# Causal mask of three diagonal tiles per chunk through spare rows of the low positions' product

### What is the reference?

```python
q, k = q + pe, k + pe
causal = jnp.tril(jnp.ones((T, T), dtype=bool))
scores = einsum('bhtd,bhsd->bhts', q, k) / sqrt(D)
scores = where(causal, scores, -inf)
probs = softmax(scores, axis=-1)
...
```

### What does the change do?

The diagonal pieces of the chunks 2 and 3, all but the narrowest of each (pieces 20, 21, 22 and 36, 37, 38), no longer have the bf16 product. The last product of these pieces has 116 rows instead of 68: the 48 new rows hold, on the query side, a mark (1.0) for each of 3 tiles x 16 queries, and on the key side -1e30 where the key's place is past that query's. GpSimd makes the marks at the start, ScalarE copies them into the query side at pieces 7 and 12, and GpSimd fills the key side with four operations of 64 partitions x 256 elements, behind its low parts of pieces 12, 13, 15 and 16. The index row no longer lies over a buffer of the probabilities. TensorE waits for the four fills before the marked pieces, and before the last product of every piece whose key tile is 8 or later; VectorE waits for the marks before it places the maxima of these chunks.

```diff
+GROUPS = QT - 1
+MARKED = ONES0 + QT + GROUPS * RUN
+MASKED_FROM = 2
+MASK_ROWS_AT = {12: 0, 13: 1, 15: 2, 16: 3}
+MARKS_AT = {7: 2, 12: 3}
...
-        key_index = over("key_index", [P, P], "probs", I32)
+        key_index = sb("key_index", [P, P], I32)
+        marks = sb("marks", [P, QT, P])
...
+            pool.memset(marks[:], 0.0).then_inc(S["marks_made"], 1)
...
+            pool.wait_ge(S["marks_made"], 1)
+            pool.affine_select(out=marks[:].rearrange("p r (h w) -> p r h w", w=RUN), in_=marks[:].rearrange("p r (h w) -> p r h w", w=RUN), compare_op=ALU.not_equal, fill=1.0,
+                               base=-(ONES0 + QT), pattern=[[-RUN, QT], [0, H], [-1, RUN]], channel_multiplier=1).then_inc(S["marks_made"], 1)
...
+            def mask_rows(b, n):
+                pool.wait_ge(S["probs_low_ready"], n + 1)
+                own = pos_lo[ONES0:P, MASKED_FROM * CH:].rearrange("p (c b k) -> p c b k", c=NQ - MASKED_FROM, b=QT)[:, :, b, :]
+                pool.tensor_scalar(own, key_index[ONES0:P, :].unsqueeze(1).to_broadcast([P - ONES0, NQ - MASKED_FROM, P]),
+                                   row_starts[ONES0:P, b:b + 1], row_value[ONES0:P, :], ALU.is_gt, ALU.mult).then_inc(S["mask_rows_made"], 1)
+                pool.wait_ge(S["mask_rows_made"], b + 1)
...
                 lower(probs_lo[:, n % PROB_BUFS, cols_of], probs[:, n % PROB_BUFS, cols_of], probs_hi[:, n % HIGH_BUFS, cols_of], "probs_low_ready")
+                if n in MASK_ROWS_AT:
+                    mask_rows(MASK_ROWS_AT[n], n)
...
+            def place_marks(c):
+                act.wait_ge(S["marks_made"], 2)
+                act.wait_ge(S["q_low_ready"], c // PER_HALF + 1)
+                high(q_hi_max[ONES0:P, c], marks[ONES0:P], "marks_placed")
...
+                if n in MARKS_AT:
+                    place_marks(MARKS_AT[n])
...
             def place_maxima(c):
+                if c >= MASKED_FROM:
+                    dve.wait_ge(S["marks_placed"], c - MASKED_FROM + 1)
...
-                ones_too = slice(0, ONES0 + QT)
                 diag = i // QT == c
+                marked = diag and c >= MASKED_FROM and before < GROUPS
+                ones_too = slice(0, MARKED if marked else ONES0 + QT)
+                if marked:
+                    pe.wait_ge(S["mask_rows_made"], QT)
...
-                if diag:
+                if diag and not marked:
                     pe.wait_ge(S["masks_made"], 3)
                     pe.matmul(scores[:, n % SCORE_BANKS, 0:P], ident_b[:], diagonal_b[:].rearrange("p h w -> p (h w)"), start=False, stop=False)
...
+                if i >= MASKED_FROM * QT:
+                    pe.wait_ge(S["mask_rows_made"], QT)
                 pe.matmul(into, pos_lo[ones_too, ks], q_hi_max[(ones_too,) + own[1:]], start=False, stop=True).then_inc(S["scores_ready"], 1)
```

More of the change, by code:

```diff
@@ L188, in block @@
         zeros = sb("zeros", [P, CH], BF16)
-        last_key, diagonal = (consts := sb("consts", [P, 1 + RUN]))[:, 0:1], consts[:, 1:]
+        last_key, diagonal = (consts := sb("consts", [P, 1 + RUN + QT + 1]))[:, 0:1], consts[:, 1:1 + RUN]
+        row_starts, row_value = consts[:, 1 + RUN:1 + RUN + QT], consts[:, 1 + RUN + QT:]
         gate_w, cols, rows = sb("gate_w", [P, NX]), sb("cols", [P, NB + 3]), sb("rows", [P, N_ROWS])
@@ L213, in block @@
             loaded_gens loaded_small loaded_ffn
-            zeros_made padding_cleared constants_made keys_counted masks_made cleared q_projected q_ready q_high_ready q_beside_ready q_low_ready a_projected
+            zeros_made marks_made marks_placed mask_rows_made padding_cleared constants_made keys_counted masks_made cleared q_projected q_ready q_high_ready q_beside_ready q_low_ready a_projected
             a_high_ready a_low_ready w_out_made w_out_taken x_high_ready x_low_ready pos_high_ready pos_low_ready
@@ L1188, in halves_on_rows, with mark_columns @@
     return np.concatenate([w[:, :HB], w[:, HB:]], axis=0)
+def mark_columns(core):
+    row = np.arange(P)[:, None]
+    group, of_query = (row - ONES0 - QT) // RUN, (row - ONES0 - QT) % RUN
+    starts = np.where((row >= ONES0 + QT) & (group == np.arange(QT)[None, :]), core * RUN + of_query, 2 * P)
+    is_one = (row >= ONES0) & (row < ONES0 + QT)
+    return np.where(is_one, -1, starts), np.where(is_one, 1.0, NEG)
 def kernel(**inputs):
@@ L1218 @@
             "query_rows": x[tokens].reshape(HALVES, P, E).transpose(1, 0, 2),
-            "consts": np.concatenate([(in_tile + core * RUN)[:, None], np.where(np.arange(P)[:, None] > core * RUN + np.arange(RUN)[None, :], NEG, 0.0)],
+            "consts": np.concatenate([(in_tile + core * RUN)[:, None], np.where(np.arange(P)[:, None] > core * RUN + np.arange(RUN)[None, :], NEG, 0.0),
+                                      *mark_columns(core)],
                                      axis=1).astype(np.float32),
```

### What did one profiled run look like?

One profiled execution on the slowest core, in us unless ns is written; L12 is line 12 of the kernel. 1 busy time (PEld: TensorE's weight loads), 2 busy tenths in 40 slices (PEclk: granted clock), 3 DMA queues, 4 the chain that ended last, 5 costly groups with the idle time before them and its releaser, 6 DMA issues.

```text
span 147.0 us, 2559 instructions; the slowest of 8 cores (145.7 to 147.0 us)
## 1 busy us (share of the span) xinstructions
PE 135.2 (92%) x835; PEld 114.1 (78%) x836; DVE 109.6 (75%) x282; ACT 71.3 (49%) x167; POOL 71.2 (48%) x68
## 2 busy tenths in 40 slices
PE   6979689999999999999999999999999999979910
PEld 2568469887889888888988899888888899969800
DVE  6279678999968764898969823879999522997883
ACT  3038824585443537462542517255644449628510
POOL 7137674859349733773854514466774641000000
PEclk9999999999999999999999999999999999999995
DMA  3998998930000000000000000000000000000001
GB/s 94 261 288 89 367 298 178 299 157 0 4 0 0 2 0 7 0 0 0 0 4 0 0 0 0 2 4 0 0 0 0 0 4 0 0 2 7 0 0 36
DMA packets 3625, 7.73 MB, mean 53 GB/s; under 512 B 790, under 2 KB 1308, under 8 KB 3612
## 3 DMA queue, kind: packets, MB, share of 16 engines
q1 hardware_dynamic: 3612, 7.57, 18.5%
HBM read 7.43 MB, written 0.13 MB: 51 GB/s over the span
## 4 chain that ended last, share of the span: by engine, by line
PE 84%; DVE 11%; issue 2%; ACT 1%; DVEq 0%; ACTq 0%
PE ps L895 6%; PE ps L863 6%; PE ps L885 6%; PE ps L887 5%; PE ps L886 5%; PE ps L888 5%; PE ps L908 5%; PE ps L911 5%; PE ps L909 5%; PE ps L864 5%; PE ps L982 5%; PE ps L964 4%; PE ps L944 3%; PE ps L829 3%; PE ps L938 3%
## 5 line engine op out<-in xcount | busy, mean ns | idle before, releaser
L339 POOL TENSOR_TENSOR probs_lo<-probs,probs_hi 128x512 fp32r<-128x512 f32 (+3 forms) x40 | 47.5, 1189 | 42.0 <-ACT probs_hi L469 37.2
L465 ACT ACTIVATE probs<-ps 128x512 f32<-128x512 f32 (+3 forms) x40 | 21.4, 535 | 50.9 <-PE ps L895 50.9
L594 DVE TENSOR_TENSOR prob_sums<-prob_sums,probs 128x512 f32<-128x512 f32 (+3 forms) x33 | 29.6, 896 | 6.0 <-ACT probs L465 5.1
L469 ACT ACTIVATE probs_hi<-ps 128x512 fp32r<-128x512 f32 (+3 forms) x40 | 21.2, 529 | 0.0
L548 DVE TENSOR_REDUCE part_max<-ps 128x1 f32<-128x512 f32 x24 | 15.4, 684 | 7.0 <-PE ps L864 6.8
L908 PE MATMUL ps<-probs_hi,xr_hi 128*128 128x512 f32 (+3 forms) x40 | 16.1, 404 | 0.0
L895 PE MATMUL ps<-q_hi_max,pos_lo 68*128 68x512 f32 (+3 forms) x40 | 15.8, 394 | 0.0
L885 PE MATMUL ps<-a_hi,xt_hi 128*128 128x512 f32 (+3 forms) x40 | 15.7, 392 | 0.0
L863 PE MATMUL ps<-xt_hi,a_hi 128*128 128x512 f32 (+3 forms) x40 | 14.9, 377 | 0.7 <-DVE part_max L548 0.4
L911 PE MATMUL ps<-probs_lo,xr_hi 128*128 128x512 f32 (+3 forms) x40 | 14.6, 365 | 0.0
L887 PE MATMUL ps<-a_hi,xt_lo 128*128 128x512 f32 (+3 forms) x40 | 14.6, 365 | 0.0
(11 more groups left out here) (177 smaller groups left out, 272.7 us busy)
## 6 DMA issues: line engine op xcount, KB each, us to landing
keys<-in_keys SPq DMA_DIRECT2D x4, 512.0 KB, 10.6
w_ffn<-in_ew SPq DMA_DIRECT2D x2, 768.0 KB, 14.2
x_rows<-in_x_rows SPq DMA_DIRECT2D x4, 256.0 KB, 12.3
query_side<-in_query_side SPq DMA_DIRECT2D x1, 512.0 KB, 4.7
w_ffn<-in_aw SPq DMA_DIRECT2D x2, 256.0 KB, 10.1
wq_rest<-in_wq_rest SPq DMA_DIRECT2D x1, 256.0 KB, 5.5
wk<-in_wk SPq DMA_DIRECT2D x1, 256.0 KB, 6.2
gens<-in_gens SPq DMA_DIRECT2D x1, 256.0 KB, 12.1
```

The lines of the kernel that those rows point to most:

```text
L339: pool.tensor_tensor(dst, src, high, ALU.subtract).then_inc(S[signal], 1)
L594: dve.tensor_tensor(sums, sums, new, ALU.add).then_inc(S["sums_added"], 1)
```

### How fast was the old version?

| what | value |
|---|---|
| time, median of 3 | 148.97 us |
| profiled execution: its own time | 148.68 us |
| profiled execution: span, slowest core | 147.0 us (145.7 to 147.0) |
| TensorE busy in matmuls | 135.2 us, 92% of the span |
| VectorE busy | 109.6 us, 75% |
| ScalarE busy | 71.3 us, 49% |
| GpSimd busy | 71.2 us, 48% |
| share of the chain that ended last: TensorE | 84% |
| share of the chain that ended last: VectorE | 11% |
| granted TensorE clock, by core | 0.983 to 0.993 |

### What happened to the run time?

Change in run time: -0.44%.

The changed kernel takes 148.18 us (median of 5 runs, 147.89 to 148.39) against 148.97 (median of 5, 148.67 to 149.14). The ratio is 0.9956, with a 95% interval of 0.9942 to 0.9969: 0.65 us faster, give or take 0.2. The profiled execution took 148.39 us, its span is 146.7 us on the slowest core (144.8 to 146.7).

A forecast was written before the change was run, and what follows sets the result against it. TensorE, busy 92% of the span, was taken to bound the kernel where the change acts. 148.97 less 0.7 us for six bf16 products, with a little lost again behind the attention, gave 148.35 us, range 147.9 to 148.95.

The forecast's parts named there:

- A little lost again behind the attention: After the attention pieces: a little of the 0.7 us gain is lost again, giving 148.35 us; no separate size given.
- the backlog of about 2 us: GpSimd's low parts behind the four added fills, 9.5 us in all: expected to run about 2 late despite idle time.
- 6 us of delay are free there: Piece 16's low part ends at 67.80 us, its taker starts at 73.85, so 6 us of delay cost nothing.
- The slower ending that the prediction named: Fills near 5 us each: backlog passes 6 us, TensorE stalls over 1 us, about 149.5 us; slower by over 0.2%: 0.10.

### Why was the prediction right, and where a step missed?

The time was forecast at 148.35 us in a range of 147.9 to 148.95, and faster by over 0.2% with a chance of 0.68; it is 148.18.

The main cause of the outcome is the TensorE time of the six bf16 products of the mask. TensorE is busy for 92% of the span and has no idle time in the diagonal pieces, so what it no longer does is taken off the end. The four pieces behind piece 19 took 9.89 us instead of 10.30, those behind piece 35 took 8.45 instead of 8.79, on every core alike, and no other stage moved by more than 0.03: 0.75 us in all, or 0.125 for each product. The timed ratio of 0.9956 (0.9942 to 0.9969) says 0.65 us, the medians 0.79. Two runs bound it from both sides. With the six products put back into the changed kernel, and all that it adds kept, the time was 148.79 us against 148.75 of the kernel before on the same chip. With the six products only left out of the kernel before, and nothing added, it was 148.19 us with both stages as in the changed kernel.

The price of one product was forecast at 0.11 to 0.12 us, read not from the product's own record (0.23 us) but from the distance between its neighbours, 0.58 us with it and twice 0.23 to 0.24 without. That held, 0.7 forecast and 0.75 found. The records overlap, so only the distance of starts tells what a product costs. With the product issued twice in a row in the kernel before, the six second ones cost 0.057 us each, so some 0.07 of the 0.125 is paid once, by the first short product in the row. No more than some 0.02 of it can be the price of changing to bf16 and back: in the kernel before, a lone 4-byte product of 128 columns between 512-column ones costs 0.11 us by the same distance (0.57 us, against 0.58 with the bf16 product and 0.46 without). Nor does it go with the columns alone: two products of 6 columns there add 0.11 us each. The Trainium skill ("TensorE: Matmul & The Clock Gate", Back-to-back issue gap) gives an isolated spacing of N / 2.4 + 2.5 ns at the higher clock, which for 128 columns is 56 ns; the second bf16 product agrees, at a granted clock of 0.98 of 2.4 GHz. The same section gives about 81 ns for a sustained stream of weight loads and products of 128 columns, and neither the 57 nor the 110 ns here agree with that; what was measured decides. What sets the 0.11 to 0.125 us of a short product that stands alone, its weights for one, was not separated.

Nothing was put down for going from 68 to 116 rows. That held to the hundredth: a 512-column product of either takes 0.23 us to the next. The Trainium skill says the same of a single product on few rows (the same page, the part Why this matters for your kernels: K=32 takes the time of K=128), and the trace agrees for 68, 116 and 128.

"A little lost again behind the attention", 0.08 us for which the forecast had no row, missed: from piece 39 to the end it is 26.49 us after and 26.48 before. Taking it out gives 148.97 - 0.75 = 148.2, where the time is.

A GpSimd fill was forecast at 2.4 us and four at 9.5. This term was mis-sized: they took 1.22 to 1.55 us each, 5.5 in all. It was scaled from one instance of the mask operation at the start, 1.19 us for 128 elements, on a core where it was not at its usual speed. On six of the eight cores of the kernel before the same operation took 0.73 us; on the core that was read, VectorE's copy of the queries ran from 9.43 to 10.12 us, across its start at 9.53. The copy on that core, and the mask operation on another core of the kernel before:

```profile
9.43 0.69 DVE L728 CAST q_hi_max<-q 128x1024 fp32r<-128x1024 f32 x1
```

```profile
11.38 0.73 POOL L354 TENSOR_SCALAR mask<-key_index,consts 128x128 f32<-128x128 int32 x1 [7.09 <-DMA consts<-in_consts]
```

The length of one row is not the cost of an operation before the other cores have been looked at. Accordingly the backlog of about 2 us did not come: piece 16's low part ended 0.44 us later than before, against the products around it, and its taker had 5.6 us to spare (68.67 to 74.28). The rest of what was added was hidden as forecast: ScalarE's two copies took 0.63 us each, and with the marks made GpSimd still waited 4.75 us for the constants.

"6 us of delay are free there" was the step that failed, although nothing in the changed kernel called on it. With each fill done twice (8 fills, 10.6 us, near the 9.5 of the forecast) the kernel took 148.69 us against 148.75 of the kernel before, and the whole gain was gone, but no low part was late for TensorE. The slower ending that the prediction named, fills of near 5 us each with TensorE waiting for the low parts, was not run at its size; at 10.6 us of fills the low part of piece 18 had 0.69 us left, where it had 5.04 in the kernel before. The nearest limit was another one. GpSimd's low parts, pushed together without a break from 77.37 to 83.45 us, fell over an addition of VectorE that grew from 0.69 to 1.56 us; the rotation's sum behind it was late, and TensorE lost 0.70 us between pieces 21 and 22. The slack of a buffer had been read, at one piece, and not that of the engine next door. So there is luck in the forecast time: it put the fills at 9.5 us where they took 5.5, and took the delay that they make for free, and the second error did not show because the fills were short. What four fills of 9.5 us would have cost was not run. The change escapes this, as far as the timelines tell, since its four short fills leave no backlog by then: GpSimd is idle for 1.8 us ahead of its low part at that point. That GpSimd's low parts held the addition was read from the timelines and not tried by a run that moves it alone.

### What carries over to other kernels?

Where one engine runs without idle time, a small product is worth the difference in the starts of its neighbours, not its record, and moving it into spare rows of a product that is made anyhow takes all of that off the end. Before work is given to an idle engine, look at the operation on all cores to get its undisturbed time, and check two limits: when its own results are taken, and which operations of the neighbouring engine it will now run beside. Stages measured between the same two instructions on all cores separate 0.03 us, where timed runs separate 0.2.

### What did the runs show of the hardware?

VectorE's additions with two operands in on-chip memory (SBUF) and GpSimd's operations are longer in these traces when they meet. In the changed kernel VectorE's addition of 512 elements takes 0.69 us when it starts while GpSimd is idle, and these are two of them that start while GpSimd is at a low part or a fill:

```profile
64.19 2.00 DVE L625 TENSOR_TENSOR prob_sums<-prob_sums,probs 128x512 f32<-128x512 f32 x1
...
67.42 1.79 DVE L625 TENSOR_TENSOR prob_sums<-prob_sums,probs 128x512 f32<-128x512 f32 x1
```

The second of them took 1.37 us in the kernel before, which had no fill behind piece 15's low part. The mean over the 33 additions went from 896 to 930 ns, 1.1 us more in all, off the path. More work on GpSimd does not always make them longer: with each fill done twice the same two took 1.33 and 1.04 us and the mean was 919 ns, and this addition started 0.22 us ahead of a low part and took little more than alone:

```profile
77.15 0.82 DVE L626 TENSOR_TENSOR prob_sums<-prob_sums,probs 128x512 f32<-128x512 f32 x1
```

The Trainium skill ("SBUF — State Buffer", Who interferes with whom) says that a VectorE instruction with two inputs in SBUF contends with a GpSimd instruction that reads SBUF, and that one waits for the other; these lengths, 0.69 alone and 1.56 under GpSimd's unbroken row of low parts, agree with it.

On GpSimd a fill of 64 partitions x 256 elements took 1.22 us and the same kind of operation on 128 partitions x 128 elements 0.73 us: the time grew with the elements of a partition, with half as many partitions, though less than in proportion. In the timeline of the changed kernel the fills behind pieces 15 and 16, which lie beside VectorE's additions, took 1.55 us.

A short TensorE product among long ones cost 0.11 to 0.125 us on all eight cores, in bf16 or with 4-byte operands, with 128 columns or with 6; only the second of two bf16 products in a row came at 0.057.
